# Macaron block on one core: split, wait and constant work moved, and TensorE turning the unit matrix in five gaps

### What is the reference?

```python
x = x + 0.5 * ffn(layernorm(x))
x = x + attn(layernorm(x))
x = x + 0.5 * ffn(layernorm(x))

def ffn(xt):                       # 15 experts, top 3 of them per token, and one shared network of width 512
    scores = softmax(xt @ gate_w.T)
    topk_w, topk_idx = top_k(scores, 3); topk_w /= sum(topk_w)
    h = fc1_w[e] @ xt + fc1_b[e]               # 2 x 256 per expert
    a = gelu(h[256:]) * h[:256] * geglu_mult[e]
    y = sum over chosen e of topk_w * (fc2_w[e] @ a + fc2_b[e])
    ys = s_fc2(gelu(gs) * xs * s_geglu_mult)   # the shared network
    return y + ys

def attn(x):                       # 16 heads, key width 8, value width 16
    delta = shifted(x) - x
    low = tanh((x + delta * mu_x) @ W_x1)
    xr, xw, xk, xv, xg = x + delta * (low @ W_x2 + x_bias)
    r, k, v, g = xr @ W_r, xk @ W_k, xv @ W_v, xg @ W_g
    w = -exp(tanh(xw @ W_w1) @ W_w2 + b_w2)
    o_t = r_t S + (r_t u k_t) v_t;  S = exp(w_t) S + k_t v_t       # a scan over the 4096 tokens
    return (groupnorm(o) * gn_w + gn_b) * silu(g) @ W_o
```

### What does the change do?

In routing, ScalarE and VectorE split the next chunk's input ahead of the first activation of this chunk, not behind it. ScalarE no longer waits at the end of routing for its stores to land; GpSimd waits for them before its first indirect add and VectorE before its first write of the low weights, both in experts. In experts the activations of blocks 0 to 7, which no split product reads, are no longer split. In attention, VectorE's centring of the value weights and GpSimd's head mask, which wait for all 16 weight loads, are placed behind the first chunk's reciprocal and offset. TensorE transposes the unit matrix into PSUM tiles that are free: 20 times before the last second-layer product of routing, 12 times at the start of experts, 24 times before and 24 times behind the first transposes of attention, and 24 times before and 18 times behind the last output transposes of attention.

```diff
--- before.py
+++ after.py
@@ -36,6 +36,7 @@
 NF = T * TOPK // P
 NB = NF + E - 1
 U = 10
+WHOLE = U - 2
 NQ = NB // U
 R = 5
 WORDS = 3
@@ -146,8 +147,8 @@
             with ExitStack() as we:
                 w1 = sb(f"{tag}_w1", [P, E * W1], scope=we)
                 w2 = sb(f"{tag}_w2", [P, E * KF * D], scope=we)
-                route(tag, x_src, w1, w2, sums)
-                experts(tag, w1, w2, sums)
+                s_out = route(tag, x_src, w1, w2, sums)
+                experts(tag, w1, w2, sums, s_out)
 
         def route(tag, x_src, w1, w2, sums):
             first = tag == "m1"
@@ -564,14 +565,16 @@
                             dve.scalar_tensor_tensor(
                                 aT[f % 2][:, :], ph[f % 2][:, 0, :], bs1[:, f:f + 1], ge[:, f % 2, :],
                                 ALU.add, ALU.mult).then_inc(s_a, 1)
-                            if f:
+                            if f > 1:
                                 a_low(c, f - 1)
-                            elif c:
+                            elif f == 0 and c:
                                 a_low(c - 1, KFS - 1)
                             if f < len(between):
                                 between[f]()
-                            if f == 1 and c + 1 < NC:
-                                x_low(c + 1)
+                            if f == 1:
+                                if c + 1 < NC:
+                                    x_low(c + 1)
+                                a_low(c, 0)
                     ch.link(dve.memset(one_e[:, :], 1.0))
                     for c in range(NC + 4):
                         if c < NC:
@@ -683,12 +686,12 @@
                             after(act, s_a, c * KFS + f - 1)
                             act.activation(ge[:, f % 2, :], ph[f % 2][:, 1, :], ACT.Gelu,
                                            bias=bs1[:, KFS + f:KFS + f + 1]).then_inc(s_ge, 1)
+                            if f == 1 and c + 1 < NC:
+                                x_high(c + 1)
                             if f:
                                 a_high(c, f - 1)
                             elif c:
                                 a_high(c - 1, KFS - 1)
-                            if f == 1 and c + 1 < NC:
-                                x_high(c + 1)
                             if f == 2 and c:
                                 halve(c - 1)
                         if c:
@@ -728,7 +731,6 @@
                     a_high(NC - 1, KFS - 1)
                     halve(NC - 1)
                     store(NC - 1)
-                    act.wait_ge(s_out, 16 * NC)
 
                 @block.tensor
                 def _(pe):
@@ -826,9 +828,13 @@
                             ranks(c - 4)
                     for c in range(NC):
                         turn(c)
+                    pe.wait_ge(s_a, NC * KFS - 1)
+                    for _ in range(20):
+                        pe.transpose(ph[0][:, 0, 0:P], ident[:, :], ident[:, :])
                     fc2(NC - 1)
-
-        def experts(tag, w1, w2, sums):
+            return s_out
+
+        def experts(tag, w1, w2, sums, s_out):
 
             def s(n):
                 return sem(f"{tag}e_{n}")
@@ -890,6 +896,8 @@
                     for b in range(NB):
                         pool.wait_ge(s_meta, b + 1)
                         pool.wait_ge(s_ysb, b + 1)
+                        if b == 0:
+                            pool.wait_ge(s_out, 16 * NC)
                         after(pool, s_add[b % 2], 16 * (b // 2))
                         whole = sums[b % 2].shape[0] > T
                         pool.indirect_dma_start(
@@ -925,7 +933,7 @@
                     def gelu(h, q):
                         b = U * h + q
                         act.wait_ge(s_h, b + 1)
-                        after(act, s_alo, b - 1)
+                        after(act, s_alo, b - 1 - WHOLE)
                         if isinstance(h, int) and h == 0:
                             after(act, s_y, b - 1)
                         for f in range(KF):
@@ -953,7 +961,7 @@
                                 copy_x(*at(h, q, 1))
                             if q in (1, 6):
                                 words.append(word_of(act, h, len(words)))
-                            if not first or q >= 1:
+                            if not first or q >= U - 1:
                                 a_high(*at(h, q, -1))
                             gelu(h, q)
                             if first:
@@ -985,11 +993,13 @@
 
                     def a_low(h, q):
                         b = U * h + q
-                        dve.wait_ge(s_ahi, b + 1)
+                        dve.wait_ge(s_ahi, b + 1 - WHOLE)
                         dve.tensor_tensor(aTs[q % 2][:, 1, :, :], aT[q % 2][:, :, :], aTs[q % 2][:, 0, :, :].bitcast(FP32),
                                           ALU.subtract).then_inc(s_alo, 1)
 
                     def w2_low(e):
+                        if e == 0:
+                            dve.wait_ge(s_out, 16 * NC)
                         dve.wait_ge(s_whi, e + 1)
                         dve.tensor_tensor(w2_of(w2s[1], e), w2_of(w2, e), w2_of(w2s[0], e).bitcast(FP32),
                                           ALU.subtract).then_inc(s_wlo, 1)
@@ -1060,7 +1070,7 @@
 
                     def fc2(h, q, e):
                         b = U * h + q
-                        pe.wait_ge(s_alo, b + 1)
+                        pe.wait_ge(s_alo, b + 1 - WHOLE)
                         after(pe, s_yb, b - 1)
                         terms = [(i, j, k) for k in range(KF) for i, j in ((0, 0), (0, 1), (1, 0))]
                         for t, (i, j, k) in enumerate(terms):
@@ -1087,6 +1097,8 @@
                         if last:
                             for q in range(U - 2, U):
                                 fc2(h, q, expert(pe, words, q))
+                    for _ in range(12):
+                        pe.transpose(py[0][:, 0:P], ident[:, :], ident[:, :])
                     turn_x(0, 0)
                     turns(pe, turn)
 
@@ -1272,15 +1284,15 @@
                         after(pool, S["o_x1"], 16 * n)
                         pool.tensor_tensor(x1[:, :, :], parts[0][:, :, :], parts[1][:, :, :],
                                            ALU.add).then_inc(S["xsum"], 1)
+
+                    def offset(n):
+                        pool.wait_ge(S["rs"], n + 1)
+                        after(pool, S["y"], n)
+                        pool.tensor_tensor(nb[:, :], nm[:, :], rs[:, :], ALU.mult).then_inc(S["nb"], 1)
                         if n == 0:
                             pool.wait_ge(S["w"], 16 * 16)
                             pool.tensor_scalar(uhead[:, :], headsum[:, HS:HS + P], uk[:, 0:1], None,
                                                ALU.mult).then_inc(S["cst"], 1)
-
-                    def offset(n):
-                        pool.wait_ge(S["rs"], n + 1)
-                        after(pool, S["y"], n)
-                        pool.tensor_tensor(nb[:, :], nm[:, :], rs[:, :], ALU.mult).then_inc(S["nb"], 1)
 
                     def mixed(n, i, k):
                         pool.wait_ge(S[("tm0", "tm1")[k]], 5 * n + i + 1)
@@ -1378,10 +1390,19 @@
                         dve.wait_ge(S["xsum"], n + 1)
                         stats(x1, st, mv, S["st"])
 
+                    def centre_wv():
+                        dve.wait_ge(S["w"], 16 * 16)
+                        wv_h = wv[:, :, :].rearrange("p k (h v) -> p (k h) v", v=DV)
+                        ch.link(dve.tensor_reduce(wvm[:, :], wv_h, AX, ALU.add))
+                        ch.link(dve.tensor_scalar(wvm[:, :], wvm[:, :], 1.0 / DV, None, ALU.mult))
+                        dve.tensor_tensor(wv_h, wv_h, bcast(wvm[:, :], 2, DV), ALU.subtract).then_inc(S["pre"], 1)
+
                     def scale(n):
                         dve.wait_ge(S["sd"], n + 1)
                         after(dve, S["y"], n)
                         dve.reciprocal(rs[:, :], sd[:, :]).then_inc(S["rs"], 1)
+                        if n == 0:
+                            centre_wv()
 
                     def shift(n):
                         dve.wait_ge(S["yT"], n + 1)
@@ -1472,11 +1493,6 @@
                         do(mix, it + 1, 1, 0)
                         do(recur, it, 6)
                         do(variance, it - 1)
-                    dve.wait_ge(S["w"], 16 * 16)
-                    wv_h = wv[:, :, :].rearrange("p k (h v) -> p (k h) v", v=DV)
-                    ch.link(dve.tensor_reduce(wvm[:, :], wv_h, AX, ALU.add))
-                    ch.link(dve.tensor_scalar(wvm[:, :], wvm[:, :], 1.0 / DV, None, ALU.mult))
-                    dve.tensor_tensor(wv_h, wv_h, bcast(wvm[:, :], 2, DV), ALU.subtract).then_inc(S["pre"], 1)
                     for it in steps:
                         body(it)
 
@@ -1683,8 +1699,14 @@
                         pe.wait_ge(S["xi1"], 5 * n + i + 1)
                         return xi[i % 2]
 
+                    def warm(dst, count):
```

(10 more changed lines are left out.)

### Where does the old version spend its time?

How to read it: one execution, slowest core, us unless ns; L and a number is a source line. 1 busy time by engine, 2 the same in 40 slices (tenths; PEclk the granted TensorE clock), 3 DMA queues, 4 the chain that set the end, 5 groups by cost and what they waited for, 6 DMA issues and landing times. The chain is left out here.

```text
span 1558.5 us, 31658 instructions
## 1 busy us (share of the span) xinstructions
PE 1348.6 (87%) x9010; PEld 1088.2 (70%) x9011; DVE 1028.5 (66%) x2564; ACT 911.0 (58%) x2020; POOL 898.7 (58%) x744
## 2 busy tenths in 40 slices
PE   4988959999999558999999997469898799999991
PEld 3777858999999523454454554247777699999991
DVE  6646528666666436899899989276663576666661
ACT  6523348888888435555555545174333788888880
POOL 3477605555555535687788877226773255555553
PEclk9999979999999868899999999689999899999996
DMA  9545735666566530002211100236455456655556
GB/s 287 170 164 208 269 108 89 99 100 101 97 101 101 97 101 26 29 14 69 68 55 40 43 28 27 70 121 204 162 172 206 124 95 103 98 98 99 93 93 118
DMA packets 143880, 169.35 MB, mean 109 GB/s; under 512 B 21831, under 2 KB 128334, under 8 KB 142702
## 3 DMA queue, kind: packets, MB, share of 16 engines
q0 software_dynamic: 41808, 61.42, 22.3%
q1 hardware_dynamic: 93534, 98.44, 20.5%
q10 hardware_dynamic: 8448, 8.39, 1.5%
HBM read 92.28 MB, written 85.06 MB: 114 GB/s over the span
## 5 line engine op out<-in xcount | busy, mean ns | idle before, releaser
L1046 PE MATMUL m_eph<-m_exT,m_ew1s 128*128 128x128 f32 x3520 | 433.6, 277 | 2.2 <-ACT m_ew1s L914 1.4
L1046 PEld LDWEIGHTS m_eph<-m_exT,m_ew1s 128*128 128x128 f32 x3520 | 413.7, 193 | 5.4 <-issue 3.3
L895 POOL DMA_INDIRECT sum_scratch<-m_ey,m_esidx x110 | 173.5, 1577 | 173.1 <-DVE m_esidx L973 103.6
L373 POOL DMA_INDIRECT xg_scratch<-m_xg,m_pos x192 | 197.1, 1027 | 96.0 <-issue 77.0
L914 ACT ACTIVATE m_ew1s<-m_w 128x1028 f32 x220 | 233.8, 1063 | 20.1 <-issue 10.6
L981 DVE SCALAR_TENSOR_TENSOR m_eaT<-m_eph,m_ew1s,m_eaT 128x128 f32<-128x128 f32 x440 | 134.0, 346 | 126.5 <-ACT m_eaT L932 125.2
L775 PE MATMUL m_ph<-m_xTs,m_ws1s 128*128 128x512 f32 x768 | 188.0, 402 | 20.1 <-DVE m_aT L564 20.1
L1067 PE MATMUL m_epy<-m_ew2s,m_eaTs 128*128 x1224 | 195.6, 295 | 2.4 <-DVE m_ey L1003 1.3
L932 ACT ACTIVATE m_eaT<-m_eph,m_ew1s 128x128 f32<-128x128 f32 x440 | 137.8, 366 | 93.6 <-PE m_eph L1046 91.8
L1314 POOL TENSOR_TENSOR t_P<-t_S,t_rT 128x512 f32<-128x512 f32 x128 | 161.5, 1279 | 45.7 <-DVE t_S L1414 41.3
L775 PEld LDWEIGHTS m_ph<-m_xTs,m_ws1s 128*128 128x128 f32 x768 | 146.5, 194 | 55.1 <-DVE m_xTs L552 22.9
(11 more groups left out here) (218 smaller groups left out, 2188.7 us busy)
## 6 DMA issues: line engine op xcount, KB each, us to landing
m_exg<-xg_scratch SPq DMA_DIRECT2D x220, 136.0 KB, 2.3
m_w<-in_fc_wT SPq DMA_DIRECT2D x30, 512.0 KB, 6.2
t_part<-sum_scratch SPq DMA_DIRECT2D x16, 512.0 KB, 5.6
m_w<-in_fc_wT SPq DMA_DIRECT2D x30, 256.0 KB, 6.8
m_xg<-in_x SPq DMA_DIRECT2D x8, 512.0 KB, 7.4
sum_scratch<-m_xr ACTq DMA_DIRECT2D x8, 512.0 KB, 5.0
x_scratch<-t_x SPq DMA_DIRECT2D x8, 512.0 KB, 3.0
t_xr<-x_scratch SPq DMA_DIRECT2D x8, 512.0 KB, 3.9
```

The source lines that it names most:

```text
L373: pool.indirect_dma_start(out=xg_dram[:, :], out_offset=bass.IndirectOffsetOnAxis(ap=idx, axis=0), in_=rows, in_offset=None).then_inc(s_sc ...
L895: pool.indirect_dma_start(out=sums[b % 2][:, :], out_offset=bass.IndirectOffsetOnAxis(ap=sidx[b % R][:, 0:1], axis=0), in_=y[b % R][:, :], ...
L1046: last = pe.matmul(ph[q % 2][:, f, :], w1s[q % R][:, k * 2 * F + f * P:k * 2 * F + (f + 1) * P], xT[q % 2][:, k, :], start=k == 0, stop=k ...
```

### What were the times without the change?

| What | Value |
|---|---|
| median of three runs | 1559.88 us |
| profiled execution's own time | 1560.24 us |
| its span in the profile | 1558.5 us |
| busy: PE, PEld, DVE, ACT, POOL | 87%, 70%, 66%, 58%, 58% |
| granted TensorE clock, 40 to 200 us (routing m1) | 0.96 |
| 200 to 240 us (end of routing, start of experts, m1) | 0.79 |
| 240 to 480 us (experts m1) | 1.00 |
| 540 to 560 us, 560 to 580 us (attention begins) | 0.50, 0.73 |
| 980 to 1000 us (attention ends) | 0.60 |
| 1200 to 1220 us, 1220 to 1240 us (routing to experts, m2) | 0.67, 0.93 |

### Faster or slower?

Run time went down by 2.8%.

The changed kernel takes 1515.59 us (median of four runs, 1507.94 to 1517.09) against 1559.39 us; the ratio is 0.9716, 95% interval 0.9677 to 0.9754. That is faster, by 44 us. The profiled execution took 1517.09 us and spans 1515.4 us. Three of the four runs lie at 1514.83 to 1517.09 us and one at 1507.94 us, which is why the interval is wide.

A forecast was written before the change was run, and what follows sets the result against it. The prediction took the seams between stages, where nothing overlaps, as what the change shortens. Its terms, 4.5 + 4 + 2 + 5 + 3 + 2.5, sum to 21 us off 1559.39 us; it forecast 1539 us, range 1530 to 1548 us.

The forecast's parts named there:

- the split order: In routing: the changed order of the splits gives nothing to 1 us, as TensorE already runs there nearly without gaps.
- The wait for the last store: Seam of routing and experts, twice: without the wait experts starts about 2.7 us earlier, 5.4 us in both; 4.5 us kept.
- No splits for blocks 0 to 7: First turn of experts: taking the activation split away frees TensorE's 0.27 us idle per block, eight blocks, two phases: 4 us.
- Clock at the end of routing: End of the last second-layer product: 20 transposes hold the clock, about 1 us each time, 2 us.
- Start of attention: First chunk: statistics no longer wait behind the centring of the weights, 5 us; first projection and products at full clock, 3 us.
- End of attention: Last output product: sixteen matmuls took 6.29 us at half clock, 3.72 in full; the transposes should bring 2.5 us.
- The 12 transposes at the start of experts: Start of experts: given nothing, as some 6 us without work follow until the second block's rows land.
- Transposes that fail to raise the clock: Slower case: transposes delay real products at half clock while the store's tail holds up experts' first rows; 1569 us, slower 0.01.

### Why was the prediction wrong?

**The main cause.** The gain was 44 us where 21 were forecast, and what was missed is one place in the order of VectorE's instructions. With nothing changed but the order of the splits in routing, the kernel before became 26.3 us faster (1532.1 against 1558.4 us), and with only that order undone the changed kernel became 22.7 us slower. It is the main cause, 50 to 60% of the gain. The step that failed was the sentence that the split order was worth nothing to 1 us, "as TensorE already runs there nearly without gaps".

**What the order did.** In every chunk of the shared network VectorE came, behind its second product, to the low split of the first activations, which cannot be done before TensorE has ended the second layer of the chunk before. The routing tables (which row goes to which expert's block), up to 6 us of VectorE's work in the second to fifth chunks and in need of nothing from TensorE, stood behind that wait, and so did the product that TensorE needed next. In one such place VectorE idled for 6.33 us while TensorE was busy, and then TensorE waited 3.46 us while VectorE did the tables; in the other early chunks it waited 2.0 to 2.4 us. With the tables moved ahead of that wait and nothing else changed, the kernel took 1532.5 us, all that the whole order gives. The Trainium skill says the same of the engine (PSUM — Partial Sum Buffer, Engine vs sequencer instructions): "ScalarE/VectorE/GpSimdE queues are strict FIFO." The trace agrees: as soon as they stood earlier the tables ran earlier, the same instruction at 67.79 us and not at 74.76.

**The clock raised the price.** After four of the seven stalls of 2.0 to 3.5 us TensorE lost 1.7 us more, since the 24 matmuls behind them took 7.3 us and not 5.63. The granted clock between 60 and 165 us was 0.95 before and 1.00 after. The wait shrank by 19.3 us, and the busy time of the two layers' matmuls by 12.0 us: 8.9 in the first layer, also with the order alone, and 3.1 in the second, of which the order alone gave 1.6.

**Why it could be seen.** The profile of the kernel before had 20.1 us of idle time ahead of the first layer's matmuls, ended by VectorE's product, and there I should have priced it: 20.1 us of real waiting by the engine that sets the pace. "Nearly without gaps" holds for the end of the routing, from 186 to 200 us, where the granted clock is 1.00 and TensorE never waits for VectorE; the stalls are in the second to fifth chunks, where the tables are. The idle time of VectorE ahead of its low split, 77.4 us in 14 waits for ScalarE over the kernel, pointed to the same line.

**The rest of the sum was about right, partly by luck.** With the order undone the changed kernel takes 1538.2 us, so all else gave 20.2 us, where the terms added to 21. In that kernel's trace 1.8 us of the gain came before the shared network began, from nothing that was changed, and terms that were too large and too small made up for each other:

- The wait for the last store, put at 4.5 us for two seams. With the order undone it gave 2.55 us at each, 5.1 us, so the term was right for the kernel that the prediction had in mind. In the changed kernel it gave 2.5 us, all at the second seam. At the first, GpSimd's scatter of rows ends the stage: its last issue is at 192.7 us, the last store at 191.0, and the first load came 4.74 us after the store where it had come after 3.40. I had not asked what ends the stage next. Two things made it so: routing became 19 us shorter, and moving the split of the next input made the scatter itself longer, from 132 to 136 us or more. With only the tables moved the scatter's last issue is at 189.1 us, ahead of the last store at 191.0. An estimate from these times, with the 2.0 us that lie between the scatter's end and the first load: leaving the input's split where it was would bring that load 3.6 us earlier. It was not run.
- No splits for blocks 0 to 7, put at 4 us: about 2 us, half of that. From the first load of experts to the end of the phase it is 1.2 us less in one and 0.7 us less in the other. Blocks come every 3.03 us, not 3.17, as the gaps of 0.27 us went from every second block only. The rows gave "issue" and not ScalarE as what ended them, so that ScalarE caused them was argued and not read.
- Clock at the end of routing, put at 2 us for both ends: with the order undone, 1.5 us at each. In the changed kernel only the second was worth 1.5 us; without the transposes the first kept its clock all the same.
- Start of attention, put at 5 us for the moved constants and 3 us for the clock: the first projection starts 4.7 us earlier and the gain at the first stored result is 5.5 us. With the constants moved and no transposes attention as a whole is 2.7 us shorter, not 5. The first projection then still starts 4.6 us earlier, but it and the products behind it run longer at a lower clock, the projection itself 6.83 us in place of 5.87, and the 12 to 13 us behind it at 0.72 in place of 0.87. The transposes bring 2.8 us.
- End of attention, put at 2.5 us: 3.4 us. The output product went from 6.29 to 3.72 us as forecast, and the transposes of the real data ahead of it from 1.97 to 1.14 us, which I had not counted.
- The 12 transposes at the start of experts were given nothing. The first blocks' matmuls took 3.62 us in the changed kernel as they had before, and experts took 323.9 us in its first phase and 323.7 in its second, with the transposes and without them, so nothing is right.
- Transposes that fail to raise the clock, the way in which it would have ended slower, did not occur: at the start of attention the granted clock went from 0.50 to 1.00 during them.

**The sum of causes.** The traces of the kernel before and the changed one are 43.0 us apart at the last addition. By their marks the order has 28.3 us of that: 19.1 in the first routing, less the 1.3 us that the seam behind it grew, and 10.5 in the second. The transposes have 7.6 us (8.6 us in whole times), attention's constants 2.7, the wait 2.5 and the splits 2.0. The order and the transposes have runs of their own; the last three come from marks of single traces. The parts depend on each other at the first seam: in whole times the order was worth 26.3 us alone and 22.7 us within the change, where it makes the scatter end last and so takes away what the dropped wait gave there.

### What carries over to other kernels?

An idle time on the page ahead of the engine that sets the pace, ended by another engine, is to be followed to one instance in the timeline, in the stretch where it occurs, before any term of the sum is written; a stretch that happens to be clean proves nothing. On an engine with one list, look for work that needs nothing, standing behind a wait for something late: moving it ahead gave 26 us here. When a stage is shortened, ask what ends it next; here it was GpSimd's scatter, and a wait taken away at that seam then gave nothing. Move only what the stall needs: the tables alone gave the whole gain, and the input's split, moved along with them, gave nothing more and made the scatter some 4 us longer.

### What did the runs show of the hardware?

**Transposes of the unit matrix do raise the clock.** At the start of attention the granted clock was 0.50 when TensorE began twenty-four of them, which took 4.60 us, and 1.00 when they ended; the eight real transposes behind them took 1.04 us. Without them those eight took 1.94 us at 0.50. The Trainium skill states of transposes (TensorE: Matmul & The Clock Gate, Part 4: PE-mode transpose) that the full clock "doesn't engage" for them. For these float32 transposes it did, and the measurement decides.

**The same gap does not always cost the clock.** In the kernel without the transposes a wait of 2.96 us stands ahead of the last second layer of either routing. At the second routing the granted clock was 0.62 in the 4.5 us after it and the second group of 12 matmuls took 2.69 us; at the first it stayed 1.00 and they took 1.67. In the kernel before, waits of 2.00 us (first routing) and 2.38 us (second) were followed by 24 matmuls in 7.3 us, and others of 1.98 and 2.38 us by 24 in 5.7; so the length of the gap alone does not decide. The Trainium skill calls the number of matmuls that run before the clock rises "run-variable" (the same page, Part 1). At the end of the routings the outcome did not vary: three different kernels without transposes there, but with the tables moved, all kept the clock at the first end (10.35 to 10.36 us between the last two stores) and lost it at the second (11.87 to 11.89 us).

**A stretch of attention ran 5.7 us faster in a kernel that changed nothing in it.** With only the next input's split moved in routing, the stretch from the load of the fourth chunk's input to the first stored result took 76.5 us, and in the changed kernel 82.2 us, as in the kernel before. Windows over that stretch (length, busy time and count of PE, PEld, DVE, ACT, POOL, then granted clock, DMA share, GB/s), first of that kernel, then of the changed one:

```profile
625.00:640.00 15.00, 12.52 (x61) 5.43 (x61) 13.96 (x16) 9.14 (x15) 13.70 (x10) 1.00 0.00 1
640.00:655.00 15.00, 14.12 (x54) 6.83 (x52) 11.81 (x15) 8.21 (x15) 9.12 (x8) 1.00 0.00 0
```

```profile
612.00:627.00 15.00, 11.07 (x51) 4.85 (x52) 14.57 (x13) 6.42 (x11) 13.49 (x11) 0.82 0.01 2
627.00:642.00 15.00, 15.00 (x58) 6.37 (x56) 8.73 (x10) 8.54 (x14) 4.99 (x5) 0.96 0.00 0
```

The clock stayed at full speed in the one and fell to 0.82 in the other, and to the same 0.82 in the kernel before. Some 6 us of a kernel of this kind can thus come or go with a change elsewhere; the four runs of that kernel lie within 1.6 us, 1534.76 to 1536.31 us, so it is not the profiled run alone. What sets it was not tried.
